# Two-layer decoder: values on ScalarE, earlier maxima, scans behind the experts, weights fetched ahead

## The diff under test

In cross attention, the value bias is added by one three-row bf16 matmul into PSUM, and two ScalarE activations write the masked values straight into the padded operand; a VectorE addition and four GpSimd multiplications go. The final normalisation of a sequence moves from VectorE to ScalarE. GpSimd splits the first half of the maxima ahead of the variance work, and TensorE transposes them at head 10 and not 11. In experts 0, the 32 scans move from the head of VectorE's program to its end, their 32 transposes move to the start of the third part, the addition for the shared expert moves from VectorE to GpSimd behind the gathers, and buffers are shared differently. The weights of attention 1 and of two expert tiles are fetched during experts 0. In the third part, the gathered sums have two buffers, and in the first steps the projection comes before the next transposition; expert weights are rounded one step later.

```diff
--- before.py
+++ after.py
...
-TURN0, TURN1 = 11, 2
+TURN0, TURN1 = 10, 2
...
+    def fetch_expert(self, sp, t):
+        for n, name in enumerate(("l1m_gate", "l1m_up")):
+            sp.dma_start(self.w_in[:, t % 2, n], self.ins[name].rearrange("(c p) h -> p c h", p=P)[:, :, t * P:(t + 1) * P]) \
+                .then_inc(self.w_loaded[t % 2].sem, 16)
+        sp.dma_start(self.down_in[:, t % 2], self.ins["l1m_down"][t * P:(t + 1) * P]).then_inc(self.w_loaded[t % 2].sem, 16)
+
+    def fetch(self, sp):
+        for k, n in enumerate("qkvo"):
+            sp.dma_start(self.w_all[:, k], self.ins["l1_" + n].rearrange("(c p) n -> p c n", p=P)).then_inc(self.loaded, 16)
+        sp.dma_start(self.b_qk[:], self.ins["l1_bqk"]).then_inc(self.loaded, 16)
+        sp.dma_start(self.b_v[:], self.ins["l1_bv"].broadcast_to([P, D])).then_inc(self.loaded, 16)
+        sp.dma_start(self.b_o[:], self.ins["l1_bo"].broadcast_to([P, D])).then_inc(self.loaded, 16)
+        sp.dma_start(self.select[:], self.ins["select1"].bitcast(BF16)).then_inc(self.select_loaded, 16)
+        for t in range(2):
+            self.fetch_expert(sp, t)
...
+    def values(self, slot, kc):
+        return self.v_pad[:, slot, kc].rearrange("p (k w) -> p k w", k=QUADS)[:, :, 0:P].rearrange("p k (q x) -> p k q x", q=4)[:, :, :, 0:DH1]
+
+    def split_bias(self, pool):
+        pool.wait_ge(self.loaded, self.loads)
+        self.bass.gpsimd.memset(self.bias_ones[:], 1.0).then_inc(self.prepared, 1)
...
+        self.bass.gpsimd.tensor_scalar(rows[0], row, 1.0, 0.0, ALU.mult, ALU.add).then_inc(self.prepared, 1)
+        pool.wait_ge(self.prepared, PREPARED + 2)
+        self.bass.gpsimd.tensor_tensor(self.bias_left[:], row, rows[0], ALU.subtract).then_inc(self.prepared, 1)
...
+        self.bass.gpsimd.tensor_tensor(rows[2], self.bias_left[:], rows[1], ALU.subtract).then_inc(self.prepared, 1)
+
+    def spread_bias(self, sp):
+        sp.wait_ge(self.prepared, PREPARED + 5)
+        for n in range(PARTS):
+            sp.dma_start(self.bias_parts[n:n + 1], self.bias_rows[:, n].rearrange("o c t -> o (c t)")).then_inc(self.loaded, 16)
...
+                    if a == 0:
+                        pe.wait_ge(cross.loaded, cross.loads + PARTS * 16)
+                    pe.matmul(psum[:, turn_bank, 0:KC * P], cross.bias_ones[:], cross.bias_parts[:], start=True, stop=False,
+                              skip_group_check=True)
                 mm = pe.matmul(psum[:, turn_bank, kc * P:(kc + 1) * P], source[:, a % 3, kc * P:(kc + 1) * P],
-                               w_v[:], start=True, stop=True)
+                               w_v[:], start=False, stop=True, skip_group_check=True)
...
             def turn_max(w, j):
                 need_alone(pe, max_split, w, 4 * (j + 1))
                 if j == 0 and "A" in stages:
-                    need_alone(pe, v_added, a, 1)
+                    need_alone(pe, padded, a, KC)
...
+                if "A" in stages and n == PROJECT[3] + 2:
+                    if a == 0:
+                        act.wait_ge(cross.cleared, 1 + QUADS)
+                    need(act, v_done, a, 1)
+                    need(act, weighted, u - 1, QUADS)
+                    for kc in range(KC):
+                        nc.scalar.activation(cross.values(a % 3, kc),
+                                             psum[:, PV[b % 3], kc * P:(kc + 1) * P].rearrange("p (q k d) -> p k q d", q=4, k=4),
+                                             ACT.Copy, scale=mask_col[:, a, kc:kc + 1]).then_inc(padded.sem, 1)
+                if "E" in stages and n == 13:
+                    need(act, rooted, e, 2)
+                    nc.scalar.activation(x_res[:, e], y[:], ACT.Identity, scale=rstd[:], bias=shift[:]).then_inc(done.sem, 1)
...
-                if "E" in stages and n == 10:
-                    need(dve, rooted, e, 1)
-                    nc.vector.tensor_scalar(x_res[:, e], y[:], mean_var[:, 0:1], rstd[:],
-                                            ALU.subtract, ALU.mult).then_inc(done.sem, 1)
...
-                if "A" in stages and n == PROJECT[3] + 2:
-                    need(dve, v_done, a, 1)
-                    need(dve, padded, a - 1, 4)
-                    nc.vector.tensor_tensor(v_tmp[:], psum[:, PV[b % 3], 0:D].rearrange("p (c o) -> p c o", c=KC),
-                                            b_v[:].unsqueeze(1).broadcast_to([P, KC, P]), ALU.add).then_inc(v_added.sem, 1)
...
+            if "B" in stages:
+                split_max(b, 0)
             if "E" in stages:
                 need_alone(pool, moments, e, 1)
                 nc.gpsimd.tensor_scalar(var_eps[:], mean_var[:, 1:2], 1.0, LN_EPS, ALU.mult, ALU.add).then_inc(eps_added.sem, 1)
-                need_alone(pool, eps_added, e, 1)
+                nc.gpsimd.tensor_scalar(neg_mean[:], mean_var[:, 0:1], -1.0, 0.0, ALU.mult, ALU.add).then_inc(eps_added.sem, 1)
+                need_alone(pool, eps_added, e, 2)
                 nc.gpsimd.tensor_tensor(rstd[:], var_eps[:], half[:, 0:1], ALU.pow).then_inc(rooted.sem, 1)
-            if "B" in stages:
-                split_max(b, 0)
...
-                if a == 0:
-                    pool.wait_ge(cross.cleared, 1 + QUADS)
-                need_alone(pool, v_added, a, 1)
-                need_alone(pool, weighted, u - 1, QUADS)
-                col = mask_col[:, a].unsqueeze(2).unsqueeze(3).broadcast_to([P, KC, 4, DH1])
-                for k in range(QUADS):
-                    src = v_tmp[:].rearrange("p c (q k d) -> p c q k d", q=4, k=4)[:, :, :, k]
-                    nc.gpsimd.tensor_tensor(v_pad[:, a % 3, :, 4 * k:4 * k + 4, DH1 * k:DH1 * (k + 1)], src, col, ALU.mult) \
-                        .then_inc(padded.sem, 1)
+                need_alone(pool, rooted, e, 1)
+                nc.gpsimd.tensor_tensor(shift[:], neg_mean[:], rstd[:], ALU.mult).then_inc(rooted.sem, 1)
             if "B" in stages:
                 split_max(b, 1)
...
+                need(pool, shared, NG - 2, 2)
                 for g in range(NT):
                     need(pool, r_turned, g - 2, 2)
+                    if g == 1:
+                        need(pool, shared, NG - 1, 2)
...
                     need(pool, rows_loaded[s], NT // 2 - 1, GROUP * 16)
+                with pool.Fori(0, NG) as g:
+                    for k in range(2):
+                        two = bass.ds(g * 4 + 2 * k, 2)
+                        nc.gpsimd.tensor_tensor(x_sh[:, two], without_x[:, k, bass.ds(g * BANK, BANK)].rearrange("p (b d) -> p b d", d=D),
+                                                x_res[:, two], ALU.add)
...
-                def turn_scans(j):
-                    need(pe, scanned, 2 * j + 1, KC)
-                    need(pe, s_copied, j - 4, 1)
-                    for b in range(2 * j, 2 * j + 2):
-                        for kc in range(KC):
-                            mm = pe.transpose(psum[:, S_BANKS[j % 4], (b % 2 * KC + kc) * P:(b % 2 * KC + kc + 1) * P],
-                                              kv[:, kc, b * P:(b + 1) * P], ident[:])
-                    mm.then_inc(s_turned.sem, 1)
...
-                for j in range(NB // 2):
-                    turn_scans(j)
                 pe.wait_ge(ws_loaded, 32)
-                need(pe, s_copied, NB // 2 - 1, 1)
                 raise_shared(0)
                 raise_shared(1)
                 lower_shared(0)
...
-                def copy_scans(u):
-                    need(act, s_turned, u.num, 1)
-                    nc.scalar.copy(sums[:, bass.ds(u.num * 2, 2)], psum[:, S_BANKS[u.slot]].rearrange("p (b d) -> p b d", d=D)) \
-                        .then_inc(s_copied.sem, 1)
...
-                with act.Fori(0, NB // 8) as i:
-                    for off in range(4):
-                        copy_scans(Unit(i, off, 4))
                 silu_shared(0)
...
-                dve.wait_ge(kv_loaded, 32)
-                for b in range(NB):
-                    dve.wait_ge(squared, KC * (b // 4 + 1))
-                    for kc in range(KC):
-                        at_b = kv[:, kc, b * P:(b + 1) * P]
-                        v.tensor_tensor_scan(at_b, decay[:, kc:kc + 1].broadcast_to([P, P]), at_b, 0.0, ALU.mult, ALU.add) \
-                            .then_inc(scanned.sem, 1)
...
                 dve.wait_ge(tile_found, 1)
-                need(dve, s_turned, NB // 2 - 1, 1)
+                dve.wait_ge(exp_done, 1)
...
-                need(dve, x_copied, NG - 1, 2)
-                with dve.Fori(0, NG) as g:
-                    for k in range(2):
-                        two = bass.ds(g * 4 + 2 * k, 2)
-                        v.tensor_tensor(x_sh[:, two], without_x[:, k, bass.ds(g * BANK, BANK)].rearrange("p (b d) -> p b d", d=D),
-                                        x_res[:, two], ALU.add)
+                dve.wait_ge(coding, CODING)
...
                 steps(dve, step)
+                dve.wait_ge(kv_loaded, 32)
+                for b in range(NB):
```

(148 more changed lines are left out.)

87 lines of the change are left out of this document (41 added, 46 removed).

## What the kernel has to compute

```python
x = layernorm(x + rope_attention(x))            # layer 0, 16 heads, causal
x = layernorm(x + cross_attention(x, ctx))      # layer 0: q, k, v = W @ plane + b, 16 heads of 8
#   dot = mask*dot/sqrt(8) - (1-mask)*1e6; amap = softmax(dot)*mask; out = amap @ v
x = layernorm(x + shared(x) + sum_of_top2_of_16_experts(x))   # layer 0 experts, hidden 176
x = layernorm(x + attention(x, d=4, h=64))      # layer 1, with biases
x = layernorm(x + x * scan(r = decay*r + ctx*ctx))            # layer 1, linear recurrence along tokens
x = layernorm(x + moe_rms(x))                   # layer 1, top 2 of 8 experts plus a shared one
```

## Where the time went without the edit

| what | value |
|---|---|
| median of 3 runs | 1030.25 us (1029.03 to 1033.13) |
| profiled execution, its own time | 1029.93 us |
| its span in the profile | 1028.0 us |
| TensorE (PE) busy | 828.7 us, 81% |
| VectorE (DVE) busy | 638.1 us, 62% |
| ScalarE (ACT) busy | 441.7 us, 43% |
| GpSimd (POOL) busy | 439.5 us, 43% |
| granted TensorE clock, mean | 0.908 |

### One profiled run, no edit

The page is one execution under the profiler, slowest core; times in us unless marked ns, Lnnn a source line. Parts: engine busy times, 40 slices in busy tenths (PEclk is TensorE's granted clock), DMA queues, the critical chain, the costliest instruction groups (busy, mean ns, idle before and its releaser), DMA issues. The chain is left out here.

```text
span 1028.0 us, 19072 instructions
## 1 busy us (share of the span) xinstructions
PE 828.7 (81%) x6562; PEld 566.8 (55%) x6595; DVE 638.1 (62%) x1330; ACT 441.7 (43%) x1002; POOL 439.5 (43%) x716
## 2 busy tenths in 40 slices
PE   3599988868888888887579799923977868989996
PEld 2466665523333333322136688823766757878885
DVE  6566776557787878787288411103767885465564
ACT  1133333316576657667343244413766553322221
POOL 4765443165565656553230644236667551000000
PEclk8799999969898889889589899976998989999999
DMA  3945733033222222220190344551111000000000
GB/s 106 220 88 110 195 76 65 28 78 85 79 74 69 74 69 74 64 69 4 66 373 21 103 126 124 98 171 56 52 52 57 17 0 2 1 21 1 21 21 21
DMA packets 81032, 77.96 MB, mean 76 GB/s; under 512 B 8777, under 2 KB 76321, under 8 KB 80241
## 3 DMA queue, kind: packets, MB, share of 16 engines
q1 hardware_dynamic: 77105, 66.35, 23.7%
q0 software_dynamic: 3840, 10.49, 4.1%
HBM read 40.05 MB, written 11.01 MB: 50 GB/s over the span
## 5 line engine op out<-in xcount | busy, mean ns | idle before, releaser
L1084 DVE TENSOR_REDUCE a_neg_max<-psum 128x2 f32<-128x512 f32 x256 | 166.5, 676 | 44.5 <-PE psum L973 43.5
L1036 ACT ACTIVATE stack<-psum 128x512 f32<-128x512 f32 x256 | 147.0, 596 | 72.3 <-PE psum L983 71.5
L973 PE MATMUL psum<-stack 64*128 64x256 bf16 x512 | 100.7, 297 | 20.8 <-DVE a_neg_max L1084 19.7
L1879 PE MATMUL psum<-by_token,a_w_parts 128*128 128x512 f32 x432 | 112.1, 408 | 0.0
L983 PE MATMUL psum<-stack 64*128 64x256 bf16 x512 | 101.0, 294 | 6.8 <-DMA stack<-a_max_rows 6.2
L947 PE MATMUL psum<-stack,a_v_pad 128*32 128x256 f32 x1024 | 90.8, 430 | 3.8 <-ACT a_max_rows L1011 1.7
L1879 PEld LDWEIGHTS psum<-by_token,a_w_parts 128*128 128x128 f32 x432 | 82.1, 191 | 15.7
L973 PEld LDWEIGHTS psum<-stack 64*128 64x128 bf16 x512 | 33.0, 98 | 97.0 <-DVE a_neg_max L1084 68.3
L1331 POOL DMA_INDIRECT m_r_tok<-tokens,m_source x48 | 45.9, 957 | 82.0 <-DVE m_source L1646 41.8
L578 DVE TENSOR_REDUCE neg_max<-psum 128x4 f32<-128x512 f32 x64 | 43.6, 685 | 47.4 <-PE psum L444 47.4
L498 ACT ACTIVATE probs<-psum 128x512 f32<-128x512 f32 x64 | 38.6, 602 | 64.3 <-PE psum L423 64.3
(11 more groups left out here) (307 smaller groups left out, 1938.6 us busy)
## 6 DMA issues: line engine op xcount, KB each, us to landing
stack<-parts SPq DMA_DIRECT2D x48, 256.0 KB, 5.1
stack<-parts SPq DMA_DIRECT2D x96, 128.0 KB, 2.6
expert_results<-m_y_tok SPq DMA_DIRECT2D x12, 512.0 KB, 2.9
stack<-mask_scratch SPq DMA_DIRECT2D x32, 128.0 KB, 2.7
m_w<-in_l0m_w SPq DMA_DIRECT2D x1, 4096.0 KB, 25.0
m_w<-in_l0m_w SPq DMA_DIRECT2D x1, 2816.0 KB, 21.0
xt<-in_x_t SPq DMA_DIRECT2D x8, 256.0 KB, 6.3
x_res<-in_x SPq DMA_DIRECT2D x1, 2048.0 KB, 10.8
```

The costliest lines, as they stand in the source:

```text
L973: mm = pe.matmul(psum[:, B[n % 2], qc * T1:(qc + 1) * T1], head[:, 0, qc * P:(qc + 1) * P], head[:, 1], start=True, stop=True)
L1036: nc.scalar.activation(probs[:, (n ^ 1) % 8], psum[:, C[n % 2]], ACT.Exp).then_inc(exps.sem, 1)
L1084: nc.vector.tensor_reduce(neg_max[:, j, :, n % 2, n % 8 // 2], psum[:, B[n % 2]].rearrange("p (c t) -> p c t", t=T1), AX.X, ALU.max, negat ...
L1879: mm = pe.matmul(psum[:, (GATE, UP)[n][i % 2]].rearrange("p (b t) -> p b t", t=P), w_parts[:, wp, n, kc, t * P:(t + 1) * P], ht_parts[:, 4 ...
```

## Expected

The prediction took no engine to be full, each stage having its own limit. Cross attention 10, experts 0 5.6 and third part 8 summed to 23.6 us, so 1006.6 us; it predicted 1007 us, range 995 to 1019.

## Timing with the edit

The kernel now needs 0.81% less time.

The changed kernel takes 1022.56 us (median of 7 runs, 1021.22 to 1026.91). Its ratio to the kernel before is 0.9919, with a 95% interval of 0.9900 to 0.9939: faster by 0.8%, some 8 us, where 23.6 us were forecast. The kernel before, run more often in this comparison, had a median of 1033.13 us (7 runs, 1029.03 to 1034.03). The profiled execution of the changed kernel took 1021.46 us.

A forecast was written before the change was run, and what follows sets the result against it.

The forecast's parts named there:

- Cross attention: First split ahead of the variance brings the transposition about 0.9 us sooner; 0.7 us kept in some 14 steps, 10 us.
- The stop of 1.86 us: Cross attention: TensorE stops every step before transposing the first half of the maxima, as GpSimd reaches the split 0.91 us late.
- What ScalarE got: Cross attention: VectorE loses value addition and normalisation, ScalarE takes three operations more; part of the gain is lost to added work.
- Head of experts 0: Routing, gathers and groups come 6.6 us earlier without the scans ahead; 1 us lost at the scans' new place, net 5.6 us.
- Third part: First gather without weight loads beside it gives 3 us; moved weight splitting and earlier first projection give 5 us in the ramp.
- The strongest way to the other side: Cross attention: ScalarE delays exponentials, earlier transposition stops TensorE 1.5 us more in 16 steps (24 us): 1031 us; slower 0.03.

## Afterwards

### Why the prediction was wrong

The forecast was 1007 us (995 to 1019), and the time was 1022.56 us. The direction was right; two of the three terms of the sum were each too large by about 7 us. The main cause of the small gain is in cross attention, the number TURN0 = 10; what was gained, some 8 us, is mostly the earlier routing of experts 0 (5.0 us).

- **Cross attention, forecast 10 us, the step that failed.** The prediction said that with the first split sooner, and the transposition at head 10, 0.7 us would be kept in each of some 14 steps, and that head 10 would hold the scores back only "a little". The step went from 17.08 us to 17.00 us, and the stage gave 2.9 us, 2.5 us of them in its last steps. A step is one round trip: GpSimd's second split, finishing, projection parts and first split (12.03 us before, 11.01 us after), then TensorE's transposition, then the heads behind it up to the last maximum (4.74 us before, 5.86 us after, in the step at 411 us). Head 10 puts five heads behind the transposition and not four, and TensorE's stop in front of it is about 2 us in nearly every step, after which the granted clock falls. With TURN0 put back to 11 alone, the changed kernel took 1010.29 us, ratio 0.9791, and its step 15.74 us. With only TURN0 set to 10, the kernel before took 1045.37 us, 1.17 us more a step. Of the 1.5 us that the heads behind the transposition take longer with TURN0 at 10, some 0.6 us are by estimate the added head and up to 0.9 us the clock: in a step of the changed kernel where the clock stayed at 1.00, the same work took 4.94 us and not 5.82 us.
- **The stop of 1.86 us.** The prediction has a stop in every step, and sized it by the one step shown. In the kernel before the stop is 0.88 us and 1.8 to 2.1 us by turns in eleven steps, so the 0.7 us were also counted over too many.
- **What ScalarE got.** The prediction counted the two operations taken off VectorE (0.39 us and 0.41 us a step) as part of the gain. What counted was not their length but a wait. With the split sooner alone, in the kernel before, VectorE stood 1.79 us before its normalisation for the root, and the kernel took 1045.49 us. With the normalisation also moved behind head 12, still on VectorE, it took 1020.12 us, with a step of 16.13 us. The Trainium skill, "PSUM — Partial Sum Buffer", section "Engine vs sequencer instructions", says that VectorE's queue is strictly first in, first out; the trace agrees, as the next maximum started only at 422.43 us, right behind the normalisation at 422.10 us.
- **Head of experts 0, forecast 5.6 us: right.** Scans moved behind the experts let routing start with the exponentials (525.15 us, before 532.87 us). The sources came 5.0 us sooner relative to the start of the stage, and 5.35 us were there at the third part's first gather. The scans, over 12.12 us, ended at 669.68 us, before that gather.
- **The added values in experts 0.** The shared expert's eight additions went from 0.69 us each on VectorE to 1.27 us each on GpSimd. They ended at 659.9 us, and GpSimd then stood idle for 12.92 us, so they cost nothing there. The Trainium skill, "Trainium Architecture — The Big Picture", section "The five engines, in one table", rates GpSimd two times slower at such work; the trace has 1.8 times.
- **Third part, forecast 8 us, measured 1.1 us (4.66 less 3.59): mis-sized.** The gather's landing was to give 3 us and the rest 5 us. With the weights fetched early, the first gather's data was there 3.87 us sooner. But GpSimd's fills of constants now stood before the root, and 3.44 us went. The projection ahead of the second transposition and the late rounding gave 4.24 us up to the first sum. The prediction did not look at the end of the stage: the last tile's split, one step later, makes the first tile of experts 1 wait 3.21 us. With the rounding a step sooner again, the end was 2.7 us shorter and the start 3.6 us longer, and the kernel took 1025.91 us; the intervals of the two ratios overlap (0.9934 to 0.9978 and 0.9900 to 0.9939). Late rounding thus moved time from the start of the stage to its end, and what it gains in all is not shown. No run moved the fills alone.
- **The strongest way to the other side** held a right mechanism, the earlier transposition stopping TensorE, but as 1.5 us more in each of 16 steps, and beside a delay of the exponentials by ScalarE's new operations, with which in place the step was 15.74 us once the transposition was back at head 11; slower by over 0.5% had a chance of 0.03. Measured alone the earlier transposition is 1.17 us a step, enough to take the gain of the order on GpSimd (1.02 us of its chain).

The prediction saw that GpSimd's split released TensorE's longest stop. It did not follow the loop further, to what releases GpSimd, and so did not count the heads that lie between, nor the clock at which they run.

### What to carry to other kernels

When two engines feed each other once a step, write down the whole round trip with the durations of its pieces. An operation moved to an earlier place in one queue, while it still waits there for the other engine, puts more work behind the wait and makes the step longer; move it later, or make what it waits for sooner, and leave it. Compare the pieces of several steps, and the granted clock in each: one step can be of a kind that only every second one is. Before a result is made later on one engine, look for who waits for it in order ahead of the critical work: reordering the split paid 1 us a step with that reader out of the way, and cost 1 us with it in place. At the end of a pipeline that runs one step later than it did, look for the last item's readers.

### What the runs showed of the hardware

- The granted TensorE clock moved with the stops. Over 300 to 437 us it was 0.90 before and after, 0.86 with the split alone, 0.99 with the transposition back at head 11, and 0.96 with the split sooner and the normalisation later. Of the two levels, 1.2 and 2.4 GHz, the full one was thus granted nearly throughout with head 11, where TensorE stopped at the transposition for 0.2 to 1.0 us. In the kernel before it fell after each stop of 1.8 to 2.1 us and after none of 0.88 us. The stop at the transposition is not the whole of it: with the split alone the clock fell too, after stops of 0.2 to 1.2 us, in steps in which TensorE also waited for VectorE's next maximum (1.72 us before the matmul at 423.17 us).
- The fall went with longer work: the five heads behind the transposition took 4.94 us at a clock of 1.00 and 5.82 us at 0.71, and four heads 4.35 us at 1.00 and 4.74 us at 0.62 (kernel before, steps at 360 and 411 us).
- The data of the third part's first gather (four indirect loads) was used 6.77 us after its last issue beside fourteen loads of weights and constants, and 2.90 us after it without them. The mean busy share of the DMA engines was 0.97 from 684 to 688 us in the first case, and 0.30 from 677 to 681 us in the second.
